# A transformer block on one core: a rebuilt setup and a new order of the steps in each batch

**Profile.** How to read it: one execution, slowest core, us unless ns; L and a number is a source line. 1 busy time by engine, 2 the same in 40 slices (tenths; PEclk the granted TensorE clock), 3 DMA queues, 4 the chain that set the end, 5 groups by cost and what they waited for, 6 DMA issues and landing times.

```text
span 1058.4 us, 23971 instructions
## 1 busy us (share of the span) xinstructions
PE 971.2 (92%) x9847; PEld 718.1 (68%) x9847; DVE 682.9 (65%) x1371; ACT 425.2 (40%) x780; POOL 497.0 (47%) x462
## 2 busy tenths in 40 slices
PE   5799989999899998999899998998999988999887
PEld 3556667766687676866677666876678656875566
DVE  5587657575777756676576757676566666756344
ACT  5234543254424543354432643344433444324422
POOL 2436452664436552564535653465416645356202
PEclk9889999999999998999899999998989998998999
DMA  6322010210103000210102101020102101011000
GB/s 197 90 76 76 32 60 1 71 62 2 60 1 101 32 34 28 70 37 27 61 2 71 62 8 55 19 83 31 51 11 70 47 17 61 1 51 61 2 1 20
DMA packets 37599, 48.73 MB, mean 46 GB/s; under 512 B 9386, under 2 KB 23210, under 8 KB 37490
## 3 DMA queue, kind: packets, MB, share of 16 engines
q1 hardware_dynamic: 37490, 47.20, 13.4%
HBM read 17.80 MB, written 4.21 MB: 21 GB/s over the span
## 4 chain that ended last, share of the span: by engine, by line
PE 71%; DVE 12%; ACT 5%; issue 5%; POOL 4%; DMA 1%; SPq 1%; POOLq 0%; DVEq 0%; ACTq 0%
PE ring L1184 15%; PE ring L1031 12%; PE ring L1032 10%; PE ring L1033 10%; PE ring L1156 6%; PE av L1200 5%; PE ring L1261 2%; DVE mcol L921 2%; PE ring L1262 2%; PE ring L1263 2%; ACT xn L662 2%; DVE prod L897 2%; PE ring L1168 2%; PE ring L1092 1%; ACT pt L724 1%
## 5 line engine op out<-in xcount | busy, mean ns | idle before, releaser
L724 ACT ACTIVATE pt<-ring 128x384 f32<-128x384 f32 (+1 forms) x384 | 171.0, 532 | 232.7 <-PE ring L1184 197.5
L921 DVE TENSOR_REDUCE mcol<-ring 128x1 f32<-128x128 f32 (+3 forms) x512 | 212.1, 482 | 44.2 <-PE ring L1161 43.2
L897 DVE TENSOR_TENSOR prod<-ring,table 128x1024 f32<-128x1024 f32 x128 | 154.5, 1217 | 63.7 <-PE ring L1033 61.7
L1184 PE MATMUL ring<-rows 32*128 32x512 f32 (+3 forms) x3072 | 177.6, 331 | 7.6 <-DVE mcol L921 2.5
L1184 PEld LDWEIGHTS ring<-rows 32*128 32x128 f32 x3072 | 131.7, 185 | 59.6 <-issue 34.7
L602 POOL TENSOR_SCALAR_AFFINE_SELECT pt<-pt 128x512 f32<-128x512 f32 x128 | 80.2, 639 | 180.2 <-ACT pt L724 180.2
L575 POOL TENSOR_TENSOR rows<-prod,rows 128x1024 fp32r<-128x1024 f32 x64 | 153.3, 2411 | 8.2 <-ACT rows L703 7.8
L568 POOL TENSOR_TENSOR prod<-prod 128x512 f32<-128x512 f32 x64 | 82.1, 1284 | 151.2 <-DVE prod L897 151.2
L1156 PE MATMUL ring<-rows 32*128 32x512 f32 (+3 forms) x1024 | 77.9, 359 | 22.3 <-DVE h_lo L881 6.6
L1200 PE MATMUL av<-pt,vals 128*17 128x512 f32 (+3 forms) x1024 | 88.2, 446 | 2.8 <-POOL pt L602 2.8
L1156 PEld LDWEIGHTS ring<-rows 32*128 32x128 f32 x1024 | 43.5, 188 | 63.8 <-issue 34.3
(11 more groups left out here) (189 smaller groups left out, 1834.6 us busy)
## 6 DMA issues: line engine op xcount, KB each, us to landing
cont<-h_hi SPq DMA_DIRECT2D x96, 128.0 KB, 2.0
cont<-h_lo SPq DMA_DIRECT2D x96, 128.0 KB, 2.0
xn<-x_dram SPq DMA_DIRECT2D x8, 512.0 KB, 4.6
xr<-x_dram SPq DMA_DIRECT2D x8, 512.0 KB, 4.2
out_dram<-xr SPq DMA_DIRECT2D x8, 512.0 KB, 3.2
gate_bc<-gates_scratch SPq DMA_DIRECT2D x8, 256.0 KB, 4.5
pt<-wmod_dram SPq DMA_DIRECT2D x1, 1536.0 KB, 6.8
pt<-gup_t_dram SPq DMA_DIRECT2D x16, 96.0 KB, 2.5
```

What stands on the lines that cost most here:

```text
L724: sc.activation(pt[:, PT_AT[n] + h * w:PT_AT[n] + (h + 1) * w], ps[:, 0:w], ACT.Exp, scale=SCALE).then_inc(exp_ready.sem, 1)
L897: ve.tensor_tensor(prod[:, s % PROD, :, :], ps[:, :].unsqueeze(1).broadcast_to([P, 2, S]), table[:, :, :], ALU.mult).then_inc(rotated.sem, 1)
L921: last = ve.reduce_max(mcol[:, q, h * HR + ONE_ROW:h * HR + ONE_ROW + 1], ps[:, at:at + (q + 1) * P], AX_X)
L1184: last = pe.matmul(places[h][:, at:at + w], k[head, j * P:(j + 1) * P], q[head, q0:q0 + w], start=p == 0 and at == 0, stop=done, skip_grou ...
```

**Old kernel.**

| | before |
|---|---|
| time, median of 3 | 1059.76 us |
| profiled execution: time, span | 1060.12 us, 1058.4 us |
| TensorE matmul busy | 971.2 us (92%) |
| VectorE busy | 682.9 us (65%) |
| GpSimd busy | 497.0 us (47%) |
| ScalarE busy | 425.2 us (40%) |
| TensorE busy in 20 to 30 us | 4.65 us of 10 |
| TensorE busy in 400 to 404 us, granted clock | 2.79 us of 4, 0.50 |

**Computes.**

```python
mod = (silu(c) @ wmod).reshape(8, 6, 1, 256)          # sa, ca, ga, sb, cb, gb
ga, gb = sign(ga) * max(|ga|, 0.25), sign(gb) * max(|gb|, 0.25)
h = layernorm(x) * (1 + ca) + sa
# attention: 16 heads, content part 16, rope part 64, causal
c_q, c_kv = h @ w_dq.T, h @ w_dkv.T
q = concat(c_q @ w_uq.T, rope(c_q @ w_qr.T))          # per head
k = concat(c_kv @ w_uk.T, rope(h @ w_kr.T))
x = x + ga * (softmax(q k^T * SCALE + causal) @ (c_kv @ w_uv.T)) @ w_out.T
h = layernorm(x) * (1 + cb) + sb
# FFN: softmax over 32 experts, top 8, weights summed into 8 groups
act = silu(h @ gate_g.T) * (h @ up_g.T)               # for each group g
x = x + gb * sum_g(w_tg * (act @ down_g.T))
```

**Modification.** The setup's loads are put in a new order (x ahead of `wmod`, and `wmod` and the key weights in two pieces each), its splits are cut into pieces and spread over the list, zero fills move from VectorE to GpSimd, half of the last FFN split moves to GpSimd, `mod` is done in two halves, and two steps `heat` run 16 and 6 matmuls on the identity whose result is not read. The body's list is put in a new order; the last batch's is as it was.

```diff
-FUSE = [(c, at, min(512, NQ - at)) for at in (0, NG * NROPE, 512) for c in range(EC)]
+FUSE = [(c, at, min(512, NQ - at)) for at, c in ((0, 0), (NG * NROPE, 0), (NG * NROPE, 1), (0, 1), (512, 0), (512, 1))]
+CON_FUSED, ROPE_FUSED = 3, 4
+HEAT = [16, 6]
...
 SETUP_ORDER = """
-latent.0 latent_hi.0 latent_lo.0 fuse.1 rope.0000 rotate.0000 rope.0001 rotate.0001 combine.000 kcon.00 kcon_hi.00 kcon_lo.00 move_k.00 rope.0010 rotate.0010 rope.0011 rotate.0011 hi.000 lo.000 combine.001 fuse.2 fuse.3 hi.001 lo.001 rope.0100 rotate.0100 qcon.00 qcon_hi.00 qcon_lo.00 move_q.00 rope.0101 rotate.0101 combine.010 values.00 values_out.00 values.01 values_out.01 move_k.01 hi.010 maxima.000 reduce.000 lo.010 rope.0110 rotate.0110 maxima.001 reduce.001 rope.0111 rotate.0111 combine.011 maxima.002 reduce.002 fuse.4 fuse.5 move_q.01 shift.00 shifted.00 hi.011 lo.011 spread. split_ffn.0 split_ffn.1 load_late.
+latent.0 latent_hi.0 latent_lo.0 rope.0000 rotate.0000 split_uv. rope.0001 rotate.0001 combine.000 split_kh. kcon.00
+kcon_hi.00 kcon_lo.00 move_k.00 move_k.01 mod.1 gates. load_gu. fuse.1 hi.000 fuse.2 fuse.3 split_kl. qcon.00
+qcon_hi.00 qcon_lo.00 move_q.00 move_q.01 rope.0010 rotate.0010 rope.0011 rotate.0011 combine.001 hi.001 lo.000
+gates2. rope.0100 rotate.0100 rope.0101 rotate.0101 values.00 values_out.00 values.01 values_out.01 lo.001 combine.010
+maxima.000 reduce.000 hi.010 rope.0110 rotate.0110 maxima.001 reduce.001 split_ffn.0 rope.0111 rotate.0111 combine.011
+maxima.002 reduce.002 split_ffn.1 lo.010 fuse.4 fuse.5 shift.00 shifted.00 hi.011 lo.011 load_late.
 """
...
 def setup_steps():
-    out = [("silu",), ("stats1", 0), ("pow1", 0), ("norm1", 0), ("mod",), ("split_d",), ("split_k",), ("turn1", 0, 0), ("turn1", 0, 1),
-           ("gates",), ("modulate1", 0, 0), ("low1", 0, 0), ("modulate1", 0, 1), ("low1", 0, 1), ("fuse", 0), ("split_uv",)]
+    out = [("heat", 0), ("silu",), ("stats1", 0), ("masks",), ("split_d",), ("pow1", 0), ("norm1", 0), ("mod", 0), ("consts",),
+           ("turn1", 0, 0), ("turn1", 0, 1), ("modulate1", 0, 0), ("low1", 0, 0), ("modulate1", 0, 1), ("low1", 0, 1),
+           ("heat", 1), ("fuse", 0), ("split_k", 0)]
...
+            sp.dma_start(ct[:, :, :], c_t.rearrange("(c p) b -> p c b", p=P)).then_inc(ld_c, 16)
             sp.dma_start(xn[:, :, :], x_rows(0, 0)).then_inc(x_loaded.sem, 16)
+            sp.dma_start(wmod_st[:, :, 0:2 * E], wmod_src[:, :, 0:2 * E]).then_inc(ld_mod, 16)
...
+            pool.wait_ge(mask_made, 1)
+            pool.memset(wuk_l0[:, :].bitcast(F32), 0.0)
+            pool.memset(wuv_l0[:, :].bitcast(F32), 0.0)
+            for part_of in (1, 3):
+                pool.memset(cont[:, :, part_of, :].bitcast(F32), 0.0)
+            pool.memset(spread[:, :].bitcast(F32), 0.0)
+            pool.memset(wT[:, :].bitcast(F32), 0.0).then_inc(pool_setup, 1)
...
+                    if kind == "heat":
+                        pe.wait_ge(consts_ready, 1)
+                        ps = take_bank(pe, b, part, step)
+                        for _ in range(HEAT[step[1]]):
+                            last = pe.matmul(ps[:, 0:P], ident[:, :], ident[:, :], start=True, stop=True)
+                        last.then_inc(full_sem, 1)
```

More of the change, by code:

```diff
@@ L57 @@
                 for a in sorted({g * FI, (((g + 1) * FI - 1) // P) * P}) if a >= g * FI] for g in range(G)]
-FUSE = [(c, at, min(512, NQ - at)) for at in (0, NG * NROPE, 512) for c in range(EC)]
+FUSE = [(c, at, min(512, NQ - at)) for at, c in ((0, 0), (NG * NROPE, 0), (NG * NROPE, 1), (0, 1), (512, 0), (512, 1))]
+CON_FUSED, ROPE_FUSED = 3, 4
+HEAT = [16, 6]
 QUADS = {"score": HG, "maxima": HG}
-ONE_BANK = ("mod", "gates", "fuse", "turn1", "turn2", "latent", "values", "rope", "kcon", "qcon", "shift",
+KEYS_AT = (0, NROPE, NG * NROPE)
+ONE_BANK = ("heat", "mod", "gates", "fuse", "turn1", "turn2", "latent", "values", "rope", "kcon", "qcon", "shift",
             "logits", "gate", "up", "turn_w", "weigh", "down", "warm")
@@ new lines @@
+rope.0200 score.000 rotate.0200 load_next.1 rope.0201 exp.000 loads.0 maxima.010 rotate.0201 clear.000 qcon.01
+reduce.010 combine.020 score.001 qcon_hi.01 qcon_lo.01 rope.0210 exp.001 maxima.011 rotate.0210 clear.001 rope.0211
+reduce.011 maxima.012 rotate.0211 value.000 reduce.012 combine.021 value.001 score.002 kcon.01 exp.002 shift.01
+rope.0300 kcon_hi.01 clear.002 hi.020 kcon_lo.01 rope.0301 shifted.01 move_k.02 hi.021 lo.020 spread. stats1.1
+value.002 move_q.02 score.010 lo.021 rotate.0300 rope.0310 rotate.0301 exp.010 attn_out.00 score.011 clear.010
@@ new lines @@
+rotate.0310 pow1.1 value.010 exp.011 maxima.020 combine.030 norm1.1 rope.0311 reduce.020 score.012 clear.011
+rotate.0311 maxima.021 combine.031 exp.012 move_q.03 maxima.022 hi.030 move_k.03 reduce.021 hi.031 clear.012 turn1.10
+reduce.022 turn1.11 lo.030 modulate1.10 value.011 modulate1.11 low1.10 shift.02 maxima.030 shifted.02 low1.11
+value.012 reduce.030 score.020 attn_out.01 score.021 exp.020 maxima.031 clear.020 exp.021 value.020 reduce.031
+clear.021 lo.031 maxima.032 value.021 reduce.032 score.022 shift.03 exp.022 rope.1000 shifted.03 clear.022 score.030
@@ new lines @@
+rotate.1000 value.022 rope.1001 exp.030 attn_out.02 score.031 rotate.1001 clear.030 combine.100 value.030 exp.031
+score.032 clear.031 latent.1 exp.032 rope.1010 hi.100 clear.032 latent_hi.1 value.031 lo.100 latent_lo.1 value.032
+rotate.1010 kcon.10 rope.1011 attn_out.03 kcon_hi.10 wofold.0 qcon.10 rotate.1011 mix.00 qcon_hi.10 qcon_lo.10
+combine.101 kcon_lo.10 move_q.10 mix.01 mixed.00 move_k.10 hi.101 rope.1100 mixed.01 move_q.11 values.10 rope.1101
+stats2.0 values_out.10 rotate.1100 pow2.0 move_k.11 maxima.100 rotate.1101 norm2.0 maxima.101 reduce.100 combine.110
@@ new lines @@
+turn2.00 values.11 modulate2.00 reduce.101 turn2.01 lo.101 rope.1110 modulate2.01 low2.00 rope.1111 hi.110 low2.01
+logits.0 values_out.11 up.00 logits_copy.0 turn_l.0 gate.00 top.0 rotate.1110 up.01 tanh.00 rotate.1111 ex.0 gate.01
+top2.0 gate.02 tanh.01 gated.00 turn_w.0 gated.01 up.02 wT.0 upped.00 tanh.02 upped.01 gate.03 wT_lo.0 weigh.00
+weigh.01 weighed.00 up.03 gated.02 inner_hi.00 tanh.03 upped.02 gate.04 inner_lo.00 gated.03 weigh.02 tanh.04 gate.05
+gated.04 weighed.01 up.04 tanh.05 upped.03 inner_hi.01 weighed.02 inner_lo.01 weigh.03 upped.04 weigh.04 inner_hi.02
@@ L85 @@
+up.05 gated.05 inner_lo.02 weighed.03 weigh.05 weighed.04 inner_hi.03 maxima.102 upped.05 inner_lo.03 down.00
+weighed.05 inner_hi.04 reduce.102 inner_hi.05 inner_lo.04 inner_lo.05 lo.110 shift.10 join.00 down.01 combine.111
+shifted.10 hi.111 join.01 lo.111 store.0
 """
@@ L208, in flat, with keys_to, keys_from @@
             return tile.rearrange(f"{dims} -> {dims[0]} ({dims[2:]})")
+        def keys_to(area, k, rest):
+            c0, c1 = KEYS_AT[rest:rest + 2]
+            return area[:, k, c0:c1].rearrange("p (b h d) -> p b h d", h=HG, d=HALF)
+        def keys_from(k, rest):
+            c0, c1 = KEYS_AT[rest:rest + 2]
+            return wk_st[k][:, c0:c1].rearrange("p (b d h) -> p b h d", h=HG, d=HALF)
         def by_parity(area, q):
@@ L229, in block_program @@
         mask_st = prod[0:HR, 0, :, 0:P]
-        gates, gates_abs = xr_flat[0:B, 0:2 * E], xr_flat[0:B, 2 * E:4 * E]
+        gates, gates_abs = (flat(xn[0:B, 2 * i:2 * i + 2, :], "p t e") for i in range(2))
         ring = [ctx.enter_context(nc.psum_tensor(f"ring{i}", [P, 512], F32)) for i in range(RING)]
@@ L234, in block_program @@
         turned_lg, ex, kept = (av[:, i * TT * NX:(i + 1) * TT * NX].rearrange("p (t n) -> p t n", t=TT) for i in range(3))
-        ld_wo, ld_d, ld_mod, ld_q, ld_k, ld_tab, ld_small, ld_ffn, ld_down, ld_idx = (
-            sem(n) for n in ("ld_wo", "ld_d", "ld_mod", "ld_q", "ld_k", "ld_tab", "ld_small", "ld_ffn", "ld_down", "ld_idx"))
+        ld_wo, ld_d, ld_c, ld_mod_rest, ld_k_rest, ld_mod, ld_q, ld_k, ld_tab, ld_small, ld_ffn, ld_down, ld_idx = (
+            sem(n) for n in ("ld_wo", "ld_d", "ld_c", "ld_mod_rest", "ld_k_rest", "ld_mod", "ld_q", "ld_k", "ld_tab", "ld_small", "ld_ffn", "ld_down", "ld_idx"))
         x_loaded = Count(sem("x_loaded"), 1, 16)
@@ L284, in block_program @@
         down_added = Count(sem("down_added"), 2)
-        keys_split = sem("keys_split")
+        keys_split, keys_lo_rest, keys_rest_hi = sem("keys_split"), sem("keys_lo_rest"), sem("keys_rest_hi")
         silu_ready, mod_read, mod_ready, gates_read = (sem(n) for n in ("silu_ready", "mod_read", "mod_ready", "gates_read"))
@@ L366, in block_program @@
         ORDER = {part: sorted(PLACES[part][0], key=PLACES[part][0].get) for part in PLACES}
-        SETUP_READ = {("mod",): (mod_read, 1), ("gates",): (gates_read, 1),
+        SETUP_READ = {("mod", 0): (mod_read, 1), ("mod", 1): (mod_read, 2), ("gates",): (gates_read, 1),
                       **{("fuse", i): (fuse_read, i + 1) for i in range(len(FUSE))}}
@@ L382, in last_use @@
                 prev, shift = ORDER["body"][back], -1
```

(125 more changed lines are left out.)

11 lines of the change are left out of this document (removed).

**Effect.** New time over old: 0.9626, so faster.

| | before | after |
|---|---|---|
| time, median | 1059.87 us (4 runs) | 1021.17 us (4 runs, 1017.39 to 1024.64) |
| ratio to before | | 0.9626, 95% interval 0.9587 to 0.9665 |
| profiled span | 1058.4 us | 1015.7 us |
| mean granted clock | 0.964 | 0.983 |

The account below looks back on a forecast made before the run. TensorE, busy 92% of the span, was taken to bound the kernel. From 1059.8 us the forecast took 24 us for seven bodies and 9 us for the setup, giving 1026.8 us; it predicted 1027 us, between 1009 and 1046 us.

Parts of the forecast that it names:

- The hole before `turn2`: Within a batch, TensorE's largest hole, before the first step needing the normalised attention output: 24.4 us of waiting in eight batches.
- How the hole is closed: Ahead of turn2: rope.1101 and maxima.101, six matmuls and a maxima step, give 2.6 us of filler against the 3.1 us hole.
- The price of the half clock: Just after turn2: eight matmuls take 0.43 us instead of 0.23 us, 1.6 us more; with the hole about 4.7 us a batch.
- 3.5 us a batch: Gain credited to the body, with a little from smaller waits, over seven bodies: 24 us.
- 9 us for the setup: Setup gain: about 6 us before the first projection, about 4 us at the first exp, against GpSimd's zero fills; counted 9 us.
- The first projection: In the setup, starts at 28.7 us; loading x first, splitting half the keys and moving gates back should save about 6 us.
- The `heat` matmuls: In the setup: should hold the clock up where setup matmuls take 0.43 us; no separate gain given.
- The feared stall in the FFN part, 4 us a batch: New FFN order stalls TensorE 4 us or more a batch, fills eat setup's gain: about 1066 us; chance of slower 0.05.
- The last batch: The end of the kernel: it keeps its order and gains nothing.

**Why the prediction was right in its time and wrong in some of its steps.**

The forecast was 1027 us (1009 to 1046 us) and 1021.17 us were measured. The direction and the place were right; the sum came out because the setup was overrated (9 us, none measured) and the body underrated (24 us, 39 measured). That these two errors nearly cancel is luck.

**Main cause: the new order of the steps in the body.** With the old setup and only the new order of the body the kernel took 1019.76 us, ratio 0.9623 to before, against 0.9626 for the whole change. The body's seven periods (from one `mix`, the output product of the attention, to the next) fell from 863.3 to 824.2 us. In them TensorE, which was busy for 92% of the span, loses half of its waits (56.3 to 27.0 us from 100 us on) and most of its stretches at half clock (58 to 14 us).

**The hole before `turn2` (the transposes that wait for the norm) as the largest loss: right.** It was 24.4 us of waiting in eight batches and is 4.0 us. With the new order only around `turn2`, on both sides of it, the ratio was 0.9772 (0.9703 to 0.9841), about 24 us of the 40 us that the whole order brings by its ratio.

**How the hole is closed: wrong.** The forecast counted 2.6 us of matmuls moved ahead of `turn2` against a hole of 3.1 us, as if the place from which they are taken had no need of them. With these steps moved alone the kernel took 1064.35 us, ratio 1.0037: the hole came back at the first FFN step, 21.6 us in seven batches. That step waits for the low part of the transposed rows, 1.8 us after TensorE has run dry (405.8 to 407.57 us), and for a PSUM bank of the ring whose reader VectorE only reached at 408.61 us. The new order also puts `values.11` and `rope.1111` behind `turn2`, and pulls `reduce.101`, the reader of the banks, forward; with all of this, and nothing else of the new order, the hole did not come back (1040.91 us, ratio 0.9772). Which of the two is needed these runs do not tell.

**The price of the half clock: one term left out, its size not refuted.** The forecast took 1.6 us a batch, eight matmuls at 0.43 instead of 0.23 us. In the batch that it read, seven are 0.43 us and the eighth 0.28 us, 1.4 us more; and the eight transposes ahead of them are at half clock too, 1.97 instead of 1.09 us, 0.9 us more. In that batch the hole with all of this behind it costs 3.1 + 1.4 + 0.9 = 5.4 us, not 4.7 us. With the hole filled by 12 matmuls of no use in each of seven batches, and the norm not a moment sooner, the kernel took 1046.39 us against 1059.78 us, 13.4 us less, or 1.9 us a batch (1.0 to 2.7 us by the interval, so the forecast's 1.6 us cannot be told from it); the low stretch was not as long in every batch of the kernel before: the granted clock is 0.66 in 399 to 409 us, but 0.83 in the like stretch 277 to 287 us. Around the transposes the granted clock was 0.57 before (399 to 407 us) and 1.00 with the hole filled (394 to 402 us). The Trainium skill, TensorE: Matmul & The Clock Gate, section "What's actually happening", says that the clock gate has two levels, 1.2 and 2.4 GHz, and that idling brings the lower one; the trace agrees, with a matmul of the same 512 columns every 0.43 us and every 0.23 us. The section "HAM oscillation — how this bites in real kernels" tells of waits that throw the engine back to the lower level over and over; here it was so at the hole of each of the seven bodies.

**3.5 us a batch: too low.** The forecast credited less than its own price of the hole, 4.7 us, and next to nothing for other waits. Measured from the first to the last `mix` it is 5.6 us, 39.1 us in seven periods, where 24 us were forecast. TensorE's waits from 100 us on add up to 56.3 us before and 27.0 us after, 29.3 us less: 20.4 us of that is the wait for the norm, and the rest is small waits, from which the forecast expected little. What is left of the 39.1 us, some 10 us, fits the clock; filling the hole gave 13.4 us, so the two measures of it agree only roughly. With the new order only around `turn2` the waits still add up to 41.4 us. In the like period it took 119.7 us, the whole order 117.7 us, and the kernel before 122.1 us. Waits which that kernel still had and the changed one has lost or cut, in seven batches, are a `maxima` step for `h_lo` (6.6 us), `shift` for the maxima (5.8 to 2.8 us), `down` for GpSimd's low part (7.1 to 1.3 us). Which single moves do it was not tried, nor why two of that kernel's seven periods took 125.0 and 123.7 us: these two alone are 13.6 us longer than the like periods of the whole order, of 21.4 us in all seven.

**9 us for the setup: wrong, it is none that can be measured.** With the new setup and the old order of the body the kernel took 1060.7 us, ratio 1.001 (0.998 to 1.0039); with the new order of the body the two setups gave 1021.17 and 1019.76 us. The forecast added up time that steps of the setup lose at their own place. The first projection is indeed 5.9 us sooner (28.66 to 22.75 us), but what was put off comes later on the same engines. Against the kernel with the old setup and the same new body, one execution of each, the lead is 3.4 us at the first matmul into `av` (83.5 against 80.1 us), 1.4 us at the transposes of the next batch's rows (106.40 against 105.03 us) and 1.0 us at the first `mix` (141.45 against 140.43 us); between the first two of these points the changed kernel waits 1.5 us for VectorE's rotation products (`prod`), the other not at all. With the old body the new setup reached the first `mix` later, at 146.43 us against 144.14 us. One suspect, the 12 us in which SyncE issues the FFN weight loads ahead of the q parts, is not enough to explain it: with the loads put later the first `maxima` came 3.7 us sooner and the first matmul into `av` no sooner (80.7 against 80.1 us). The `heat` matmuls did not secure the clock either; with the new setup and the old body it was 0.51 from 30 to 46 us. The median granted clock of all executions was lower with the new setup in front of either body: 0.961 against 0.964 with the old one, and 0.978 against 0.984 with the new one. No kernel without the `heat` matmuls was run, and which of the postponed steps give the lead back stays open.

**The feared stall in the FFN part, 4 us a batch, did not come.** From 100 us on no wait of TensorE for the rotations or `top2` is above 0.6 us in total in the changed kernel. What grew is its wait for the exponentials of the attention, from 2.0 to 8.5 us in total. The last batch, with its old list, gained nothing (50.9 and 51.1 us from its `mix` to the end).

**What to carry to other kernels.**

When an in-order engine idles for a result, moving work ahead of the wait helps only if the place it came from can spare it and if the buffers it fills are read in time: count the filler on both sides of the dependent step, and move the readers with it. Price a hole in TensorE's work with the half clock behind it, transposes included. A setup that reaches its first matmul sooner has gained nothing until a later fixed step, such as the first matmul of the steady work, is sooner as well.

**What the runs showed of the hardware that was not expected.**

Twelve useless matmuls in each of seven holes of 3.1 us made the kernel 13.4 us faster (1046.39 against 1059.78 us), though they did no part of the result. Where the hole was moved behind `turn2`, the half clock moved with it. And the granted clock of the same setup differs between executions: from 30 to 60 us it was 0.85 in the changed kernel and 0.67 with the same setup in front of the old body, where it held 0.51 for 16 us; the old setup had from 0.82 to 0.92 in that stretch in the five kernels that share it.
